# Feed-forward stages: one TensorE signal per slot, x turned two slots ahead, h two and the down projection four slots behind

### What does this kernel compute?

```python
def _moe_forward(x):                      # x: layernorm of the residual, (4096, 256)
    tidx, tw = _route(x, router_weight, e_bias)   # 16 experts, 4 per token, weights
    g = jnp.einsum('th,eih->tei', x, gate_w)      # 128 inner columns
    u = jnp.einsum('th,eih->tei', x, up_w)
    h = silu(g) * u
    yo = jnp.einsum('tei,ehi->teh', h, down_w)
    routed = jnp.einsum('te,teh->th', combine(tidx, tw), yo)
    shared = _mlp(x, sh_gate_w, sh_up_w, sh_down_w)   # 2 x 128 inner columns
    return routed + shared
x = x + 0.5 * ffn(layernorm(x))
x = x + attn(layernorm(x))                # state-space layer
x = x + 0.5 * ffn(layernorm(x))
```

### What does the change do?

The work of a feed-forward stage from the seventh event on is laid out in slots, one per unit (a unit is one routed event or one half of a shared one; a route event is a slot with no unit). In a slot TensorE turns the h of the unit two slots back, multiplies gate and up of the slot's own unit, multiplies the down projection of the unit four slots back (three for shared ones) and turns the x of two slots ahead. Only the last instruction of the slot signals, through `slot_done`; ScalarE waits for it once per slot, and VectorE's copies of h and of the shared y wait for the same one. `gated` and `hT_copied` replace the signals of VectorE. The counting and packing of the routing move to the head of the next slot. The diff, cut (the rest removes the old tables and signals, adds `after`, `after_event` and the first six events' loops with the signals as they were, and lets the loads of x wait for `slot_done`):

```diff
+START = HEAD - 1
+AHEAD = 2
+TURN_H = 2
+DOWN_ROUTED = 4
+DOWN_SHARED = 3
...
+@dataclass
+class Slot:
+
+    event: int
+    first: bool
+    last: bool
+    unit: int | None = None
+    turns: list = field(default_factory=list)
+    turn_h: int | None = None
+    down: int | None = None
+
+
+class Slots:
+
+    def __init__(self, events):
+        self.events = events
+        self.slots, self.first, self.of_unit, self.units, self.of_output = [], {}, [], [], []
+        outputs = [(kind, n) for kind, n in events if kind != "route"]
+        for k in range(START, len(events)):
+            kind, n = events[k]
+            self.first[k] = len(self.slots)
+            for u in range(max(1, UNITS_OF[kind])):
+                slot = Slot(k, u == 0, u + 1 >= UNITS_OF[kind])
+                if UNITS_OF[kind]:
+                    slot.unit = len(self.units)
+                    self.units.append((kind, n, u))
+                    self.of_unit.append(len(self.slots))
+                self.slots.append(slot)
+        self.count = len(self.slots)
+        for k in range(START + 1, len(events)):
+            self.slots[self.turned_in(k)].turns.append(k)
+        done = [s for s in self.slots if s.unit is not None and s.last]
+        for yy, slot in enumerate(done):
+            routed = self.units[slot.unit][0] == "routed"
+            if routed:
+                self.slots[self.of_unit[slot.unit] + TURN_H].turn_h = slot.unit
+            at = self.of_unit[slot.unit] + (DOWN_ROUTED if routed else DOWN_SHARED)
+            if at >= self.count:
+                at = len(self.slots)
+                self.slots.append(Slot(len(events), False, False))
+            self.slots[at].down = yy
+            self.of_output.append(slot.unit)
+
+    def turned_in(self, k):
+        return max(self.first[k] - AHEAD, 0)
+
+    def routed_before(self, j):
+        return sum(kind == "routed" for kind, _, _ in self.units[0:j])
+
...
         def take_xT(k):
-            act.wait_ge(xT_in_psum, k + 1)
+            if k <= START:
+                act.wait_ge(xT_in_psum, k + 1)
             A.copy(xT[:, k % 2], turned(k)).then_inc(xT_ready, 1)
 
...
-            for u in range(UNITS_OF[kind]):
-                silu(j)
-                if done_at(j) and done_at(j)[0] == "routed":
-                    take_y(*done_at(j)[1], done_at(j)[2])
-                j += 1
...
+        for s, slot in enumerate(SLOTS.slots):
+            event = EVENTS[slot.event] if slot.event < len(EVENTS) else None
+            if slot.first:
+                if event in (("shared", 4), ("routed", (0, 0))):
+                    next(other, None)
+                if fresh and event in FIRST_NORMALIZE:
+                    normalize(FIRST_NORMALIZE[event])
+            act.wait_ge(slot_done, s + 1)
+            if slot.unit is not None:
+                silu(slot.unit)
+            for k in slot.turns:
+                take_xT(k)
+            if slot.down is not None and OUTPUTS[slot.down][0] == "routed":
+                take_y(slot.down)
+            if slot.last:
+                if event == ("route", 11):
+                    squash(1)
+                if event == ("route", 15):
+                    squash(2)
+                if not fresh and event in SECOND_NORMALIZE:
+                    normalize(SECOND_NORMALIZE[event])
+                if event in LAST:
+                    next(other, None)
...
             if UNITS[j][0] == "routed":
                 V.tensor_tensor(h[:, j % 2, :].rearrange("p (s i) -> p s i", s=2),
                                 gu_ps[:, j % 2].rearrange("p (s c) -> p s c", s=2)[:, :, P:2 * P],
-                                sg[:, j % 2, :].rearrange("p (s i) -> p s i", s=2), ALU.mult).then_inc(h_ready, 1)
+                                sg[:, j % 2, :].rearrange("p (s i) -> p s i", s=2), ALU.mult).then_inc(gated, 1)
             else:
-                V.tensor_tensor(hT[:, j % 4], gu_ps[:, j % 2, 2 * P:4 * P], sg[:, j % 2, :], ALU.mult).then_inc(hT_done[j % 2], 1)
-
-        def take_hT(j):
-            dve.wait_ge(hT_in_psum, routed_units(j) + 1)
-            V.tensor_copy(hT[:, j % 4], hT_bank[j % 2][:, 0:2 * P]).then_inc(hT_done[j % 2], 1)
-
-        def take_part(r, yy):
-            dve.wait_ge(y_in_psum, yy + 1)
+                V.tensor_tensor(hT[:, j % 4], gu_ps[:, j % 2, 2 * P:4 * P], sg[:, j % 2, :], ALU.mult).then_inc(gated, 1)
+
+        def take_hT(s, j):
+            dve.wait_ge(slot_done, s + 1)
+            V.tensor_copy(hT[:, j % 4], hT_bank[SLOTS.routed_before(j) % 2][:, 0:2 * P]).then_inc(hT_copied, 1)
+
+        def take_part(s, yy):
+            dve.wait_ge(slot_done, s + 1)
+            r = OUTPUTS[yy][1]
...
+        for s, slot in enumerate(SLOTS.slots):
+            if slot.first and EVENTS[slot.event] == ("routed", (0, 0)):
+                next(other, None)
+            if slot.unit is not None:
+                gate(slot.unit)
+            if slot.turn_h is not None:
+                take_hT(s, slot.turn_h)
+            if slot.down is not None and OUTPUTS[slot.down][0] != "routed":
+                take_part(s, slot.down)
+            if slot.last:
+                after(slot.event)
...
         def gate_up(j, k, experts):
             pe.wait_ge(xT_ready, k + 1)
-            if j >= 2 and UNITS[j - 2][0] != "routed":
-                pe.wait_ge(hT_done[j % 2], j // 2)
+            if j >= 2:
+                pe.wait_ge(gated, j - 1)
             if UNITS[j][0] == "routed":
...
-            last.then_inc(gu_ready, 1)
+            return last
 
         def turn_h(j):
-            pe.wait_ge(h_ready, routed_units(j) + 1)
+            n = SLOTS.routed_before(j)
+            pe.wait_ge(gated, j + 1)
+            if n >= 2:
+                pe.wait_ge(hT_copied, n - 1)
             for s in range(2):
-                last = T.transpose(hT_bank[j % 2][:, s * P:(s + 1) * P], h[:, j % 2, s * P:(s + 1) * P], ident[:])
-            last.then_inc(hT_in_psum, 1)
-
-        def down(j, yy, experts):
-            pe.wait_ge(hT_done[j % 2], j // 2 + 1)
-            if UNITS[j][0] != "routed":
-                pe.wait_ge(hT_done[(j - 1) % 2], (j - 1) // 2 + 1)
+                last = T.transpose(hT_bank[n % 2][:, s * P:(s + 1) * P], h[:, j % 2, s * P:(s + 1) * P], ident[:])
+            return last
+
+        def down(yy, experts):
+            j = SLOTS.of_output[yy]
+            if UNITS[j][0] == "routed":
+                pe.wait_ge(hT_copied, SLOTS.routed_before(j) + 1)
+            else:
+                pe.wait_ge(gated, j + 1)
             if yy >= 2:
...
-            last.then_inc(y_in_psum, 1)
+            return last
...
+        for s, slot in enumerate(SLOTS.slots):
+            k = slot.event
+            kind, n = EVENTS[k] if k < len(EVENTS) else (None, None)
+            j = slot.unit
+            if slot.first:
+                for g in range(NG):
+                    if k == count_event[g]:
+                        pe.wait_ge(xT_ready, k + 1)
+                        count(g, k)
+                    if k == pack_event[g]:
+                        pe.wait_ge(xT_ready, k + 1)
+                        pack(g, k)
             if kind == "routed" and n == (0, 0):
                 pe.wait_ge(score_ready, NG)
                 next(other, None)
                 for piece in range(1, len(PIECES_W)):
                     pe.wait_ge(w_in[piece], 32)
-            for u in range(UNITS_OF[kind]):
+            if slot.turn_h is not None:
+                last = turn_h(slot.turn_h)
+            if kind in ("route", "both") and slot.first:
+                last = router(k, n)
+            if j is not None:
                 if j == 0:
                     pe.wait_ge(w_in[0], 32)
                 if kind == "routed":
@@ -1103,26 +1174,18 @@
                         word[g, 0] = load_word(g, 0)
                     ex = [(word[g, (2 * i + s) // PER] >> (4 * ((2 * i + s) % PER))) & 15 for s in range(2)]
                 else:
-                    ex = [u, u]
-                gate_up(j, k, ex)
+                    ex = [UNITS[j][2]] * 2
+                last = gate_up(j, k, ex)
                 experts[j] = ex
                 if kind == "routed" and (2 * n[1] + 2) % PER == 0 and n[1] + 1 < RP[n[0]]:
                     word[n[0], (2 * n[1] + 2) // PER] = load_word(n[0], (2 * n[1] + 2) // PER)
-                if done_at(j):
-                    down(j - 2, done_at(j)[2], experts)
-                if j >= 1 and UNITS[j - 1][0] == "routed":
-                    turn_h(j - 1)
-                j += 1
-            for g in range(NG):
-                if (kind, n) == COUNT_AT[g]:
-                    if k + 2 == HEAD:
-                        pe.wait_ge(xT_ready, HEAD)
-                    count(g, k)
-                if (kind, n) == PACK_AT[g]:
-                    pack(g, k)
-            if (kind, n) in (("routed", (0, 0)),) + LAST[1:5]:
+            if slot.down is not None:
+                last = down(slot.down, experts)
```

(91 more changed lines are left out.)

2 lines of the change are left out of this document (removed).

### What did one profiled run look like?

The page is one execution under the profiler, slowest core; times in us unless marked ns, Lnnn a source line. Parts: engine busy times, 40 slices in busy tenths (PEclk is TensorE's granted clock), DMA queues, the critical chain, the costliest instruction groups (busy, mean ns, idle before and its releaser), DMA issues.

```text
span 1695.4 us, 22687 instructions
## 1 busy us (share of the span) xinstructions
PE 1349.2 (80%) x6904; PEld 1146.2 (68%) x6904; DVE 905.3 (53%) x2190; ACT 659.1 (39%) x1088; POOL 954.1 (56%) x1002
## 2 busy tenths in 40 slices
PE   5847577958969869999999998978655599597891
PEld 5736455847858758888888887867544488485781
DVE  5626241224436898878878867774543122352343
ACT  2223222423424555666566565623211134232330
POOL 2664844054254767977977986327385701534436
PEclk9869797988979989999999999989677899788896
DMA  9951344445655520010010001053233435465533
GB/s 357 403 184 69 118 153 146 156 150 197 209 183 173 178 83 13 27 38 14 26 38 13 25 26 69 26 203 111 99 126 133 151 110 173 155 210 183 182 133 108
DMA packets 86917, 218.39 MB, mean 129 GB/s; under 512 B 16272, under 2 KB 28560, under 8 KB 85904
## 3 DMA queue, kind: packets, MB, share of 16 engines
q1 hardware_dynamic: 62224, 149.82, 24.8%
q0 software_dynamic: 24576, 67.14, 12.0%
HBM read 109.43 MB, written 107.48 MB: 128 GB/s over the span
## 4 chain that ended last, share of the span: by engine, by line
PE 50%; DVE 19%; issue 15%; another core or an unknown queue 10%; ACT 4%; POOL 2%; DVEq 0%; POOLq 0%; ACTq 0%
PE ps L1025 12%; PE ps L1054 9%; PE ps L1030 6%; PE ps L993 5%; DVE at_xs L1784 3%; PE ps L1984 3%; PE ps L1986 3%; PE ps L1985 3%; PE ps L2045 2%; DVE f_xin L791 2%; PE ps L1038 2%; PE ps L1009 2%; PE ps L2046 1%; PE ps L2034 1%
## 5 line engine op out<-in xcount | busy, mean ns | idle before, releaser
L452 POOL DMA_INDIRECT f_gbuf<-yg,f_rows x256 | 264.8, 1035 | 394.1 <-DMA yg<-f_yo 245.2
L426 POOL DMA_INDIRECT xg<-f_xn,f_rows x256 | 254.1, 992 | 175.8 <-DVE f_rows L719 105.8
L1025 PE MATMUL ps<-f_wgu,f_xT 128*128 x1248 | 318.5, 401 | 18.1 <-issue 13.5
L1054 PE MATMUL ps<-f_wd,f_hT 128*128 x624 | 185.4, 424 | 150.1 <-DVE f_hT L776 89.0
L1025 PEld LDWEIGHTS ps<-f_wgu,f_xT 128*128 128x128 f32 x1248 | 241.5, 204 | 52.2 <-issue 22.6
L768 DVE TENSOR_TENSOR f_h<-ps,f_sg 128x256 f32<-128x256 f32 x156 | 66.2, 424 | 369.4 <-ACT f_sg L503 219.6
L1054 PEld LDWEIGHTS ps<-f_wd,f_hT 128*128 128x128 f32 x624 | 127.0, 210 | 182.9 <-issue 165.6
L490 ACT COPY f_xT<-ps 128x512 f32<-128x512 f32 x212 | 124.2, 586 | 218.4 <-PE ps L993 107.9
L503 ACT ACTIVATE f_sg<-ps 128x256 f32<-128x256 f32 x156 | 60.2, 386 | 278.8 <-PE ps L1025 164.0
L1030 PE MATMUL ps<-f_xT,f_wgu_sh 128*128 128x256 f32 x512 | 140.4, 434 | 26.5 <-DVE f_hT L772 19.5
L513 ACT COPY f_yo<-ps 128x512 f32<-128x512 f32 x156 | 91.5, 587 | 136.4 <-PE ps L1054 67.6
(11 more groups left out here) (258 smaller groups left out, 2657.4 us busy)
## 6 DMA issues: line engine op xcount, KB each, us to landing
f_xq<-xg SPq DMA_DIRECT2D x78, 512.0 KB
yg<-f_yo SPq DMA_DIRECT2D x156, 256.0 KB
xg<-f_gbuf SPq DMA_DIRECT2D x39, 512.0 KB, 7.1
f_wgu<-in_gate_up SPq DMA_DIRECT2D x4, 1280.0 KB
f_xin<-in_x SPq DMA_DIRECT2D x8, 512.0 KB, 7.1
xg<-f_xn,f_rows POOLq DMA_INDIRECT x256
f_gbuf<-yg,f_rows POOLq DMA_INDIRECT x256
x<-f_xin SPq DMA_DIRECT2D x8, 512.0 KB, 4.6
```

Source lines behind the costliest of these rows:

```text
L426: G.indirect_dma_start(xg[0:USED[g] * P, :], bass.IndirectOffsetOnAxis(ap=rows[g][:, b, k:k + 1], axis=0), xn[:, SUB * TILE0[g] + b, :], N ...
L452: G.indirect_dma_start(gbuf[:, n % GBUF, k, :], None, yg[0:USED[g] * P, :], bass.IndirectOffsetOnAxis(ap=rows[g][:, b, k:k + 1], axis=0), ...
L1025: last = T.matmul(gu_ps[:, j % 2, s * 2 * P:(s + 1) * 2 * P], x_of(k, s, d), weight(wgu[:, :, d, :], experts[s]), start=(d == 0), stop=(d ...
L1054: last = T.matmul(y_ps[:, yy % 2, s * D:(s + 1) * D], hT[:, i % 4, s * P:(s + 1) * P], weight(wd if kind == "routed" else wd_sh, experts[i ...
```

### What were the times without the change?

| | us |
|---|---|
| median of 3 runs | 1694.94 |
| lowest and highest | 1694.23 and 1701.98 |
| the profiled execution | 1697.17 |
| its span in the trace | 1695.4 |

### Faster or slower?

The kernel now needs 2.3% more time.

| | us |
|---|---|
| before, median of 10 runs | 1698.46 (1693.17 to 1706.44) |
| after, median of 10 runs | 1736.69 (1733.26 to 1745.25) |
| after over before | 1.023, 95% interval 1.0206 to 1.0255 |
| the profiled execution after | 1737.13, span 1735.1 |

A forecast was written before the change was run, and what follows sets the result against it. The prediction took TensorE to bound the feed-forward stages only while GpSimd is quiet, with late signals costing 267 us elsewhere. Gaining 145 us of that gave 1695 - 145 = 1550 us, range 1485 to 1635 us.

The forecast's parts named there:

- TensorE is the limit only where GpSimd is quiet: Feed-forward stages: TensorE busy all 50 us from 300 to 350 us, only 31 from 350 to 400 with GpSimd's indirect transfers.
- The excess is late signals, not work: Both feed-forward stages: routed pairs spread over 267 us too much, 369 and 406 us against 254 each, blamed on late signals.
- Four signals at 2.9 us each: Routed pairs under indirect transfers: 11.6 us per pair, four signals delivered one after another; one would fit a 3.25 us slot.
- Pairs in these phases take 3.5 to 5 us: Routed pairs during indirect transfers would fall from 11.6 us to 3.5 to 5 us, gaining 145 of 267 us.
- The strongest way to the other side: Delay per hand-off, nothing saved; two extra 6.5 us slots delay two groups in both stages, 26 us: 1720 us; slower 0.07.

### Why was the prediction wrong?

The main cause of the outcome: the change reduces the number of TensorE's signals, and that number has no price that could be measured. With four signals put back into every slot the kernel took 1739.45 us beside 1736.69 with one. Where GpSimd's scatters run in a long row, a routed pair takes 10.0 us whatever the count: the median distance from silu to silu was 10.04 us before the change, 10.03 after it and 10.06 with four signals put back. So nothing is gained. That the kernel loses 2.3% instead has causes of its own: about half of the loss came back when silu and y were released sooner, and the other half isn't explained.

- *TensorE is the limit only where GpSimd is quiet.* Right for long rows of indirect transfers, and shown by trial: 32 useless gathers in a stretch where GpSimd had been idle took TensorE from 39 to 29 us busy in 42 and put the later pairs 21 to 23 us back.
- *The excess is late signals, not work.* Half right. Under scatters the signal of a slot reaches its reader 8 to 13 us after the row that sends it, and 0.03 us after it when they have ended. But the distances between the arrivals go with the matmuls between them, so the rows' ends don't tell when the work is done. Under gathers the rows themselves are held up: in the changed kernel the four transposes of one x start at 393.35, 394.24, 396.35 and 398.45 us and wait for nothing that the profile shows, where four otherwise take 0.60 us in all.
- *Four signals at 2.9 us each, so one fits into a slot of 3.25 us.* This is the step that failed. I divided one pair's 11.6 us by its four signals. With four signals put back into every slot the pairs under scatters stayed 10.06 us apart. The distances between arrivals go with what TensorE computed: four matmuls of the down projection or four transposes of x 1.4 us, eight gate-and-up matmuls 5.8 to 7.2 us. With x turned twice over, four matmuls more and not a signal more, the median distance of a pair grew from 10.0 to 11.2 us, in one run and with single distances from 8.7 to 18.7 us. I could have read this before: the records of the kernel before had one signal 1.5 us after another where four matmuls of the down projection lay between, and 4.3 to 5.7 us where eight of gate and up did.
- *Pairs in these phases take 3.5 to 5 us, and 145 us come back.* It followed from the failed step; measured, 0 came back. One slot more of slack for each reader doesn't help either: with it the pairs stayed 10.0 us apart.
- *The strongest way to the other side: the delay isn't per signal, and the two slots of the down projection cost 26 us, 1720 us.* This is the way it went, to 1737 us, though not for that reason alone, and I gave it too little weight, 0.07. It spread the loss over both stages; the trace has 37 of 40 us in the first. And the later y is only a part of the loss. With a signal of its own for the silu, and the down projection one of the two slots sooner, the kernel took 1716.03 us, a ratio to the kernel before of 1.011 (1.0072 to 1.0149) in place of 1.023 (1.0206 to 1.0255): half of the loss. With the sooner down projection alone the ratio was 1.0202 (1.0147 to 1.0257), so most of that half probably goes to the silu, which the single signal holds back behind the down projection and the next x. With only the loads of x moved ahead of the y stores that had come to stand before them it was 1.0157 (1.0107 to 1.0207); that gain doesn't add to the other.
- About 1.1%, 18 us, stays open. In the trace of the kernel with the silu's own signal, 11 us lie at the hand-over to the next layer: from the last routed pair to the bias product go 53.9 us, before the change 42.9. SyncE issues the load of the next layer's weights behind the last stores of y, 9.8 us after the start of the last routed pair before the change, 15.7 us after it in the changed kernel and 13.5 us in this one. No run moved that load, so what it costs isn't shown. Putting TensorE's first products of the next layer back where they stood took 3 us off this stretch and nothing off the kernel (1741.96 us, ratio 1.0222).

The Trainium skill has a rule on signals: "TensorE: Matmul & The Clock Gate", section "The cost: per-tile semaphore tail", says of tiles that share the array that their increments serialize, at about 26 ns each. Carried over to the products of a slot, three signals fewer would be worth 0.08 us per slot, an estimate; the run with four signals is too coarse to show so little (ratios 1.0255 and 1.023, their intervals overlap).

### What carries over to other kernels?

Before removing signals, put the arrivals beside what was computed between them: if the distance follows the work and not the count, merging signals only delays the first reader to the last product. A deeper pipeline hides a lateness, but not a pace; so ask first whether a signal is merely late or whether each waits for the one ahead of it. Here short blocks of gathers delayed none of TensorE's signals while long rows of scatters cost it two thirds of its pace, so breaking up the rows is what to try next; no run tried it. When a result is moved some slots later, look for all that stands behind it in another engine's program order, as here the loads of x behind the stores of y.

### What did the runs show of the hardware?

While GpSimd issues scatters in a long row, the rows of TensorE's matmuls go on, but their signals come late, up to 13.3 us in the row of 32 shown above, in order: four matmuls of the down projection are 1.4 us apart, eight of gate and up 5.8 to 7.2 us. Under a row of 28 gathers (362.1 to 398.5 us) the lateness reached 19.1 us (a slot that ends at 383.03 us, its silu at 402.10). Those held back arrive within 2 us of the last scatter, and within 5 us of the last of those gathers. Blocks of four gathers, 5 us long and 3 us apart (406.0 to 419.0 us), delayed none. Plain transfers don't do this: with the DMA engines at a share of 0.44 and no work on GpSimd, TensorE was busy 49 of 50 us. ScalarE's signals weren't late in the same stretch: a gate of VectorE started at 267.77 us, 0.03 us after the end of the silu that releases it (267.36, 0.38 us long).

The Trainium skill, "Perfetto Trace Analysis", section "Tensor Engine Instruction (MATMUL, LD_WEIGHTS)", says that a matmul's end in the profile is estimated and that its semaphore is updated later, when PSUM has acknowledged the writes. The trace agrees that the two differ, by 0.01 us without indirect transfers and by 8 to 13 us in a long row of scatters; what holds the signals back in between, no run here shows.
